# Mixing batches 1 to 3 of the first feed-forward phase inside attention

## The diff under test

In the first feed-forward block only batch 0 is loaded and mixed. The loads of batches 1 to 3 are issued as the first thing in attention's SyncE queue, into `probs`, which is free until the first exponentials. VectorE mixes batch 1 before it normalises it, batch 2 behind that, and batch 3 behind the first round of maxima. ScalarE waits for the mixes before it writes the part of `probs` concerned. `weight` is kept for the whole program. The second feed-forward block is as before.

```diff
+        weight = keep("weight", [P, 2, NT], F32)
...
+def mix_tokens(dve, nc, tokens, both, weights, mixed_upto, mix_done, tokens_done):
+
+    for i in range(TT):
+        nc.vector.scalar_tensor_tensor(tokens[:, i, :], both[:, i, 0:D], weights[:, 0, i:i + 1], tokens[:, i, :],
+                                       ALU.mult, ALU.add).then_inc(mix_done, 1)
+    for i in range(TT):
+        dve.wait_ge(mix_done, mixed_upto + i + 1)
+        last = nc.vector.scalar_tensor_tensor(tokens[:, i, :], both[:, i, D:2 * D], weights[:, 1, i:i + 1],
+                                              tokens[:, i, :], ALU.mult, ALU.add)
+    last.then_inc(tokens_done, 1)
...
-                for c in range(NCH):
+                for c in range(1 if first else NCH):
                     sp.dma_start(landing_of(c).rearrange("p (a b) -> p a b", b=2 * D),
...
-                for c in range(NCH):
-                    mix(c)
-                    if first and c == 0:
+                for c in range(1 if first else NCH):
+                    dve.wait_ge(mixed_loaded[c], 16)
+                    dve.wait_ge(sum_done, NCH)
+                    own = slice(c * TT, (c + 1) * TT)
+                    mix_tokens(dve, nc, x[:, own, :], landing_of(c).rearrange("p (a b) -> p a b", b=2 * D),
+                               weight[:, :, own], c * TT, mix_done, tokens_done)
+                    if first:
                         dve.wait_ge(tokens_done, 1)
...
 in attention:
+        def landing_of(c):
+
+            at = {1: 0, 2: 1, 3: 4}[c] * 2 * TT * D
+            return probs[:, :, :].rearrange("p s c -> p (s c)")[:, at:at + 2 * TT * D].rearrange("p (a b) -> p a b", b=2 * D)
...
             @block.sync
             def _(sp):
+                for c in range(1, NCH):
+                    sp.dma_start(landing_of(c), mixed[c * 2 * S:(c + 1) * 2 * S, :]
+                                 .rearrange("(i p w) d -> p i (w d)", p=P, w=2)).then_inc(landed[c - 1], 16)
                 sp.dma_start(bv[:, :], bv_in.partition_broadcast(P)).then_inc(small_loaded, 16)
...
                 def exps(b, s):
                     pr = probs[:, s % (2 * HG), :]
                     act.wait_ge(early_scores, b * H + s + 1)
+                    if s in (0, 6):
+                        act.wait_ge(tokens_done, 2 + (s == 6))
...
+                def mix(c):
+                    dve.wait_ge(landed[c - 1], 16)
+                    own = slice(c * TT, (c + 1) * TT)
+                    mix_tokens(dve, nc, x[:, own, :], landing_of(c), weight[:, :, own], (c - 1) * TT, mix_done, tokens_done)
+
...
                 for i in range(TT):
                     values(0, i)
+                mix(1)
+                dve.wait_ge(tokens_done, 1)
                 normalise(1, 0)
+                mix(2)
                 dve.wait_ge(peak_zero, 1)
                 for k in range(U2):
                     maxima(0, 0, k, ALL)
+
+                mix(3)
+                dve.wait_ge(tokens_done, 3)
```

More of the change, by code:

```diff
@@ L103, in build @@
         ffn_in = (whole, signals, wr, table, tri_b, raw, normal, mixed, x_rows, out_rows, wg_in, wu_in, wd_in, gate_in,
-                  ident_in, iota_in, spare)
+                  ident_in, iota_in, spare, weight)
         ffn(nc, "a_", True, (wqkv, bqk, mask_b, ident_b, wqkv_in, bqk_in, maskq_in), x, xt, ident, psum, *ffn_in)
         attention(nc, x, xt, ident, psum, wqkv, bqk, mask_b, ident_b, bv_in, bo_in, wout_in, aug_in,
-                  signals)
+                  signals, mixed, weight)
         ffn(nc, "b_", False, None, x, xt, ident, psum, *ffn_in)
@@ L178, in ffn @@
 def ffn(nc, tag, first, attn, x, xt_attn, ident, psum, whole, signals, wr, table, tri_b, raw, normal, mixed, x_rows, out_rows, wg_in, wu_in,
-        wd_in, gate_in, ident_in, iota_in, spare):
+        wd_in, gate_in, ident_in, iota_in, spare, weight):
     with ExitStack() as layer:
@@ L209, in ffn @@
         total = sb("total", [P, NT], F32)
-        weight = sb("weight", [P, 2, NT], F32)
         nblk = sb("nblk", [P, E], I32)
@@ L944, in split_block_hidden @@
                                             hid_hi[0:HALF_FF, j % 2, 0:D].bitcast(F32), ALU.subtract).then_inc(bhlo_done, 1)
[L946 to L959, removed]
                 if first:
@@ L1033, in _, with attention @@
                         normalise_apply(nc, x, 0, TT, moments, rstd, 0, xt_attn, 0, xt_done)
-def attention(nc, x, xt, ident, psum, wqkv, bqk, mask_b, ident_b, bv_in, bo_in, wout_in, aug_in, signals):
+def attention(nc, x, xt, ident, psum, wqkv, bqk, mask_b, ident_b, bv_in, bo_in, wout_in, aug_in, signals,
+              mixed, weight):
     with ExitStack() as ctx:
@@ L1112, in attention @@
         x_done = sem("x_done")
+        landed = [sem(f"landed{c}") for c in range(1, NCH)]
+        mix_done = sem("mix_done")
+        tokens_done = sem("tokens_done")
         BANK_EARLY = (0, 2)
```

## What the kernel has to compute

```python
x = x + 0.5 * ffn(layernorm(x))
x = x + attention(layernorm(x))     # 16 heads of 16, ALiBi bias, causal
x = x + 0.5 * ffn(layernorm(x))

def ffn(x):                         # 8 experts, 2 for each token, and a shared part
    scores = sigmoid(x @ gate_w.T)
    w, idx = top_k(scores, 2);  w = 2.5 * w / (w.sum(-1) + 1e-20)
    shared = silu(x @ shared_wg.T) * (x @ shared_wu.T) @ shared_wd.T
    every = silu(x @ exp_wg[e].T) * (x @ exp_wu[e].T) @ exp_wd[e].T   # for each e
    return shared + (w[..., None] * every[idx]).sum(1)
```

## Where the time went without the edit

| | |
|---|---|
| Median of 3 runs | 773.02 us (771.66 to 774.13) |
| Profiled execution, its own time | 771.69 us |
| Its span | 769.9 us |
| TensorE busy (matmul) | 606.9 us, 79% |
| VectorE busy | 409.7 us, 53% |
| ScalarE busy | 291.8 us, 38% |
| GpSimd busy | 273.2 us, 35% |
| Moved by DMA | 76.18 MB, mean 99 GB/s |

### Profiler output for the unedited kernel

How to read it: one execution, slowest core, us unless ns; L and a number is a source line. 1 busy time by engine, 2 the same in 40 slices (tenths; PEclk the granted TensorE clock), 3 DMA queues, 4 the chain that set the end, 5 groups by cost and what they waited for, 6 DMA issues and landing times. The chain is left out here.

```text
span 769.9 us, 12412 instructions
## 1 busy us (share of the span) xinstructions
PE 606.9 (79%) x4106; PEld 486.0 (63%) x4106; DVE 409.7 (53%) x1016; ACT 291.8 (38%) x691; POOL 273.2 (35%) x253
## 2 busy tenths in 40 slices
PE   3899689999224678799789979898489985999960
PEld 3688478899113455566466737664378875999950
DVE  6638534544376657455654536470582592444426
ACT  3362236555101044335342435256145331555530
POOL 4373777777127100100100000000046448777740
PEclk9999979999658789899989998999769996999985
DMA  8430233533527716151705270500043201333328
GB/s 240 152 88 20 64 96 104 170 105 104 211 69 227 123 38 184 29 83 53 181 11 83 83 165 1 84 1 2 27 121 103 57 10 56 103 103 104 103 81 315
DMA packets 50597, 76.18 MB, mean 99 GB/s; under 512 B 6528, under 2 KB 28896, under 8 KB 50528
## 3 DMA queue, kind: packets, MB, share of 16 engines
q1 hardware_dynamic: 42352, 54.74, 26.9%
q0 software_dynamic: 7808, 20.61, 8.7%
q10 hardware_dynamic: 384, 0.13, 0.1%
HBM read 46.23 MB, written 29.10 MB: 98 GB/s over the span
## 5 line engine op out<-in xcount | busy, mean ns | idle before, releaser
L1531 DVE TENSOR_REDUCE peak<-psum 128x1 f32<-128x128 f32 (+3 forms) x256 | 112.2, 485 | 87.0 <-PE psum L1349 82.6
L1346 PE MATMUL psum<-kx,qx 127*128 127x256 f32 (+2 forms) x256 | 89.7, 410 | 15.8 <-DMA qx<-extended_qk 14.7
L1268 ACT ACTIVATE probs<-psum 128x896 f32<-128x896 f32 x64 | 58.7, 917 | 54.8 <-PE psum L1373 54.7
L1370 PE MATMUL psum<-qx,kx 128*128 128x512 f32 (+1 forms) x128 | 45.0, 435 | 24.1 <-DMA qx<-neg_peak 20.6
L449 POOL TENSOR_TENSOR b_wglo<-raw,b_wghi 128x704 fp32r<-128x704 f32 x1 | 1.7, 1684 | 173.8 <-ACT b_wghi L517 173.8
L1346 PEld LDWEIGHTS psum<-kx,qx 127*128 127x128 f32 x256 | 47.0, 205 | 18.8 <-issue 14.9
L1231 POOL TENSOR_TENSOR x<-x,bo 128x1024 f32<-128x1024 f32 (+1 forms) x4 | 9.4, 2340 | 131.6 <-DVE xt L166 131.6
L117 PE MATMUL psum<-b_eguhi,b_xnlo 128*128 x156 | 49.2, 357 | 3.1 <-issue 1.6
L117 PE MATMUL psum<-a_eguhi,a_xnlo 128*128 x156 | 49.0, 356 | 3.2 <-issue 1.8
L1349 PE MATMUL psum<-mask_b,ident_b 128*128 128x128 bf16 x256 | 49.7, 236 | 0.0
L1399 PE MATMUL psum<-probs,vx 128*32 128x128 f32 (+3 forms) x512 | 38.3, 449 | 1.7 <-DVE peak L1531 1.7
(11 more groups left out here) (352 smaller groups left out, 1860.6 us busy)
## 6 DMA issues: line engine op xcount, KB each, us to landing
extended_qk<-qkhi SPq DMA_DIRECT2D x32, 256.0 KB, 2.3
kx<-extended_qk SPq DMA_DIRECT2D x16, 384.0 KB, 8.7
qx<-extended_qk SPq DMA_DIRECT2D x16, 384.0 KB, 10.3
extended_qk<-qklo SPq DMA_DIRECT2D x16, 256.0 KB, 2.0
raw<-in_wg SPq DMA_DIRECT2D x16, 176.0 KB, 2.5
raw<-in_wu SPq DMA_DIRECT2D x16, 176.0 KB, 2.6
raw<-in_wd SPq DMA_DIRECT2D x16, 176.0 KB
x<-in_x SPq DMA_DIRECT2D x4, 512.0 KB, 6.6
```

What stands on the lines that cost most here:

```text
L1268: nc.scalar.activation(pr[:, off[0]:off[2]], psum[:, BANK_EARLY[s % 2]:BANK_EARLY[s % 2] + 2, :] .rearrange("p a c -> p (a c)")[:, 0:off[2 ...
L1346: pe.matmul(psum[:, bank, col:col + keys], qx[u][0:PEAK_ROW, t * UH + j, i * P:(i + 1) * P], kx[u][0:PEAK_ROW, j, 0:keys], start=col == 0, ...
L1370: pe.matmul(psum[:, bank + i, 0:S - i * P], keys(i), queries(i), start=True, stop=False, skip_group_check=True)
L1531: last = nc.vector.reduce_max(peak[:, at:at + 1], psum[:, ring[m % len(ring)], col:col + (i + 1) * P], AX_X)
```

## A guess before measuring

The prediction took a chain through three stages, VectorE's late mixes, DMA loads and reload, and VectorE's moved mixes, to set the time: 773.0 - 9.6 - 0.5 + 4.0 = 766.9 us, range 763.5 to 771.0.

## On the chip

New time over old: 0.9925, so faster.

The kernel after takes 766.7 us as the median of 20 runs (763.35 to 772.82), beside 772.77 us for the kernel before (768.57 to 775.37, 20 runs). The ratio is 0.9925, 95% interval 0.9905 to 0.9945: 5.8 us faster (4.3 to 7.3). In a second set of runs, 12 of the kernel after and 23 of the one before, it was 0.9926 (0.9895 to 0.9957).

The account below looks back on a forecast made before the run.

Parts of the forecast that it names:

- taking the mixes out of the seam gives 9.6 us: End of first feed-forward phase: only VectorE works, mixing batches 1 to 3 on the path; removing this gains 9.6 us.
- batch 0's rows land up to 0.5 us earlier, as three loads fewer are in flight: First feed-forward block: with three 1 MB loads fewer in flight, batch 0's rows may land up to 0.5 us earlier.
- the loads delay the reload by 4 us, since idle DMA time takes the rest: Attention's queue: three loads cost 8.7 us of DMA time, partly idle; reload 4 us later (bounds 1.7 and 8.7).
- the moved mixes, 3.2 us each, fit into VectorE's idle time: Attention on VectorE: two 3.2 us mixes fit 7.30 us idle before the first maxima, the third 6.10 us before 276.90.
- ScalarE's new waits for the mixes cost nothing: Attention on ScalarE: its new waits are already met by the time it reaches them, so no term is added.

## Afterwards

### Why the total came out as predicted, though one term was too small

**The main cause.** The change gains because the end of the first feed-forward block had only VectorE at work, on mixes that attention's start does not need. The seam, from batch 0's features being ready to attention's first transpose, fell from 9.8 to 0.33 us. With the late mixes and their loads simply left out of the kernel before, it took 0.9893 of its time, 8.3 us less (6.1 to 10.4). Against this stand the three 1 MB loads, which the change puts ahead of the stores that attention's first scores depend on: with them the first maxima start 6.0 to 6.7 us later after attention's first transpose.

**Step: taking the mixes out of the seam gives 9.6 us.** Right. The two traces give 9.5 us, and the kernel with the late mixes left out was faster by 6.1 to 10.4 us.

**Step: batch 0's rows land up to 0.5 us earlier, as three loads fewer are in flight.** Too large, as it entered the sum at its full 0.5. From the issue to the first mix it took 206.46 - 200.63 = 5.83 us before and 207.14 - 201.47 = 5.67 us after, so 0.16 us.

**Step: the loads delay the reload by 4 us, since idle DMA time takes the rest.** This is the step that missed, in its size: the first maxima come 37.7 and 37.0 us after attention's first transpose in two traces, against 31.0 us before, so 6.0 to 6.7 us. It was inside the bounds given (1.7 and 8.7). The loads' own time was priced well: 8.7 us was the estimate, and DMA busy time up to the reload's issue rose by 8.1 us. What failed was the share that idle time would take, 4.7 us. Of the 6.4 us that the DMA engines stood idle before, only 2.4 us were filled. The kernel before had 3.1 us of the 6.4 in the first 2.0 and the last 3.5 us of the stretch, before the first transfers were under way and while the last stores landed, and there the kernel after has 3.3 us idle; in between, idle time fell from 3.3 to 0.8 us.

The first load was not absorbed at all, though idle time stood in the middle too. Two kernels with no load of batches 1 to 3 in attention, one without the mixes and one with the mixes on other rows, had their first maxima 31.4 and 31.8 us after the first transpose. With one load it was 34.2 us, 2.4 to 2.9 us more; with three 5.2 to 6.3 us more; with six 14.3 to 14.7 us more. The last three cost their full transfer and a little more, 8.4 to 9.1 us, the second and third together only 2.8 to 3.5 us. A 1 MB load at the 390 to 410 GB/s that these loads reached takes 2.6 to 2.7 us. The loads stand at the head of the queue, and the median store took 9.8 us to land instead of 3.2. The Trainium skill, page "DMA: Bandwidth & Descriptors", section on queues, rings and completion order, says that each DMA engine takes the descriptors of one ring in order; the landing times of the stores, 3.2 and 9.8 us, agree. Why the first load cost its full transfer and the next two little over half of theirs was not settled.

**Step: the moved mixes, 3.2 us each, fit into VectorE's idle time.** They fitted, but the price was too low. VectorE waited 4.03 us for TensorE before the first maxima and 2.85 us behind the third mix. The two mixes before the maxima took 4.2 and 5.4 us, together 9.6 us instead of 6.4; the third took its 3.3 us. What was left out is GpSimd: the first pass over batch 2 took 3.75 us instead of 1.67 where GpSimd added the bias (2.37 us) at the same time, and that over batch 1 took 2.56 us, overlapped by 1.1 us of such an addition. The late reload hid this. With the mixes kept and the loads taken away the kernel took 0.9878 of the time before, no more than with neither (0.9893), but VectorE was then half a microsecond late for the first maxima. The Trainium skill, page "SBUF — State Buffer", section on who interferes with whom, says that a VectorE instruction with two inputs in on-chip memory contends with a GpSimd instruction that reads there; the trace agrees, with 2.1 us more beside the bias addition and 1.67 us for the same pass where no addition ran.

**Step: ScalarE's new waits for the mixes cost nothing.** Right. Its first exponentials start at 273.12 us, released by TensorE's scores, and the third mix had ended at 271.8 us.

**The sum.** Predicted was -9.6 - 0.5 + 4.0 = -6.1 us, and the time 766.9 us; measured are 766.7 us and -5.8 us (-7.3 to -4.3). The terms as the traces show them give -9.5 - 0.2 + 6.0 to 6.7, that is -3.7 to -3.0 us. So that the total agrees to a fraction of a microsecond is luck: the load term was 2.0 to 2.7 us too small, and 2 to 3 us of the measured gain (0.6 to 4.3 us by its interval) are not accounted for by the seam and the first reload.

**What stays open.** One thought was that part of the reload's delay is given back later in attention. The runs do not agree on it. The three loads added to the kernel before cost 9.0 us (5.5 to 12.5) for a delay of 7.3 us, and three more loads in the kernel after cost 11.4 us (8.1 to 14.7) for 8.4 to 9.1 us, so nothing came back. But the kernel after took only 3.6 us (0.7 to 6.5) more than the same kernel without its loads, for a delay of 5.2 to 5.9 us, and 2.5 us (-0.2 to 5.1) more than the kernel before without late mixes, for 5.7 to 6.3 us. What the traces do show is where the difference sits. Behind the start of the first maxima TensorE's work is the same, yet these stages took 513.4 us before and 507.6 and 504.9 us in two traces of the kernel after. They go with the granted TensorE clock: about 101 us of them at half clock before, 87 and 85 us after. Over all eight traces of the seven kernels the stages took 504.9 to 507.6 us with 85 to 90 us at half clock, 509.3 to 510.3 us with 92 to 96 us, and 513.4 us with 101 us. Whether the kernel after spends less time at half clock because of the change or by chance is not shown: two traces of it stand against one of the kernel before, and the same kernel with a single load had 87 us too.

### What to carry to other kernels

Work at the end of a block that only one engine does, and that the next block's start does not need, is worth its full length when it moves into idle time of that engine; the row that shows it is the next block's first instruction, waiting on its sequencer. The transfers that move with it are not free because the DMA engines show idle time as a mean: here three loads ahead of a short chain of stores and reloads brought 8.1 us of DMA time and delayed the first maxima behind it by 6.0 to 6.7 us, though the engines had stood idle for 6.4 us of it. Half of that idle time lay at the ends, before the first transfers ran and while the last stores landed, and there the loads ahead used none of it. Price moved loads by their bytes if they stand in the queue ahead of something on the path, and count idle time as a gain only where a window without the two ends still shows it. And a sum that comes out right is no proof of its terms: read each term from the trace.

### What the runs showed of the hardware

The same TensorE work took times that spread more than the terms argued about: the stretch from the first maxima to attention's last sum took 287.6 to 291.9 us over eight traces, and the second feed-forward block with it 217.3 to 221.5 us. The granted TensorE clock goes with it: the second feed-forward block took 221.5 us at a mean clock of 0.85, 218.2 to 218.5 us at 0.86 in three traces, and 217.4 and 217.9 us at 0.88 in two. It is so over whole executions too: of 17 runs of the kernel before on one chip the fastest, 765.8 us, had a mean granted clock of 0.903, and the slowest, 776.7 us, 0.889.

The reload itself, 3 MB in eight transfers, took 11.6 us before and 11.9 to 12.6 us in the other traces, from its issue to TensorE's first maxima. It ran at 165 GB/s with the DMA engines 0.96 busy before, and at 151 GB/s and 0.98 after, while the 1 MB loads ran at about 390 to 410 GB/s with the engines over 0.9 busy. Neither the loads ahead of it nor VectorE's mixes beside it changed it by more than a microsecond.
